# Second layer of a two-layer language-model tower: projections and output side moved in the step, causal zeroing after the exponential on GpSimd

## Chip, cores and metric

One core of a Trainium2 chip. The metric is the device time of one execution in microseconds (us), a median of runs.

## What is computed

16 sequences of 256 tokens, model width 256, 16 heads of 16. The second layer, cut from the reference (`_L0_*` before it make `h`):

```python
h = h + _L0_ffn_ref(_layernorm(h, axis=-1), L0_ffn_weight)                 # "tern": ternary weights
h = h + _L1_attn_ref(_layernorm(h, axis=-1), ...)                          # "attn": causal softmax attention
h = h + _L1_ffn_ref(_layernorm(h, axis=-1), L1_ffn_w_freq_real, ...)       # "four": one 256x256 matrix, and a bias
...
q, k, v = (jnp.einsum('bse,hde->bshd', x, W) + b for ...)
mask = jnp.triu(jnp.full((s, s), -jnp.inf, dtype=x.dtype), k=1)
scores = (jnp.einsum('bqhd,bkhd->bhqk', q, k) + mask) * inv_scale
out = jnp.einsum('bhqk,bkhd->bqhd', jax.nn.softmax(scores, axis=-1), v)
```

## The kernel before

The change touches the last of the kernel's blocks (L1266 to L1648), the second layer. It is a software pipeline over the sequences: the loop variable `b` counts steps from -3 to 16, and in a step each engine works on up to five sequences. For sequence b the transposed logits and the weighted values are made; for b+1 the logits (for their row maxima) ; for b+2 the projections, and the split of q and k in three bf16 parts each, which go through memory and come back in another layout; for b+3 the "tern" product and the norm ahead of the attention; for b-1 the attention output, the norm, the "four" product and the store. Nothing reorders the work: each engine's loop (SyncE L1327, GpSimd L1352, ScalarE L1389, VectorE L1476, TensorE L1588) is written out by hand, and engines meet at semaphores.

A step has eight slots u = 0 to 7, one for each pair of heads. In a slot TensorE makes `transposed_logits(b, u)` in PSUM banks 6 and 7, which needs the exponential of the pair before to have been read (`exp_done`), and `logits(b + 1, u)` in banks 4 and 5, which needs the maxima of the pair before (`nmax_done`). Both call `block_logits` (L1526): for each of two heads first a matmul of `mask` with the identity, 256 columns (L1533), which puts -1e30 on the forbidden side of the diagonal blocks, and then three 128x128 blocks of logits on top (L1536). ScalarE takes the exponential into `pT` (L1377, four pairs deep), VectorE the maxima (L1438). After each two pairs `weighted_values(b, g)` (L1560) multiplies `pT` with the values `va`.

Between the slots lie: `features` (L1522: four transposes of the normed `y` into bank 0), `project_features` and `project_tokens` for q, k, v, "tern" and "four" (four matmuls each: L386, L394), `heads_to_tokens` (L457: eight transposes of `xT` into banks 1 and 2) and `maxima_to_rows` (L1578: the maxima as rows, which SyncE sends through memory into two rows of the stack, the "shift", L1310). A norm is `ln_statistics` on VectorE (L354), `ln_rstd` on GpSimd (L362: add, then power -0.5), `ln_scale` on VectorE (L368). `split` (L1455) on VectorE makes the second and third part of q (a = 0) or k (a = 1) with three subtractions:

```python
dve.tensor_tensor(parts[:, a, 1], q32[:, a], parts[:, a, 0], ALU.subtract).then_inc(split_step, 1)
dve.tensor_tensor(rest[:, a], q32[:, a], parts[:, a, 0], ALU.subtract).then_inc(split_step, 1)
dve.tensor_tensor(parts[:, a, 2], rest[:, a], parts[:, a, 1], ALU.subtract).then_inc(done, 1)
```

`attention_out` (L463) divides by the denominators and adds to `h`; `res` (one tile) takes `h` plus bias (L1499), the "four" product (L1505), and is stored to `out` (L1343).

## Time and profile before

| | |
|---|---|
| median of 3 runs | 1847.3 us (1846.58 to 1850.87) |
| the profiled execution's own time | 1842.0 us |
| its span, first to last instruction | 1840.2 us |
| mean granted TensorE clock over the span (share of 2.4 GHz) | 0.955 |
| busy share: TensorE / VectorE / ScalarE / GpSimd | 89% / 68% / 59% / 28% |
| second layer, from its first norm to the end | about 1338 to 1840 us of the span |
| TensorE / VectorE / ScalarE / GpSimd busy in 1460 to 1760 us | 266.7 / 234.3 / 144.5 / 43.5 of 300 us |

A busy time is what the profile counts of an engine's instructions; the waits are told by what ended them. In the rows below an instruction of TensorE starts while its forerunner still drains, so what one costs is read from start to start.

### The profile page before, as it was taken

How to read it: one execution, taken by the hardware profiler on the slowest of the kernel's cores; microseconds unless marked ns; L12 is line 12 of the kernel's file. 1: busy time of each engine (PE TensorE's matmuls, PEld its weight loads, DVE VectorE, ACT ScalarE, POOL GpSimd, SP SyncE). 2: the span in 40 equal slices, each digit the busy share in tenths (PEclk: the TensorE clock that was granted, in tenths of full speed). 3: DMA queues.
4: the chain of work that ended last, by engine and by line, in shares of the span. 5: the costliest groups of instructions: out<-in, count | busy, mean ns of one | idle time of the engine just before them, and what ended most of it. 6: DMA issues, size and time to landing. Idle time of an engine off the chain costs nothing. (4 is left out here: it accounts for less than half of the span.)

```text
span 1840.2 us, 41543 instructions
## 1 busy us (share of the span) xinstructions
PE 1635.8 (89%) x15606; PEld 1456.7 (79%) x15606; DVE 1256.8 (68%) x3683; ACT 1089.5 (59%) x2728; POOL 524.3 (28%) x1048
## 2 busy tenths in 40 slices
PE   6767766999999999999999999999957988988986
PEld 6656655999999999999999999999846777777764
DVE  4468865776677677667757766776655877877864
ACT  2478864756766675676667576666713544544543
POOL 1468851223222222322222222323210111111110
PEclk9888987999999999999999999999977999999999
DMA  5579876123303312330331233030023343343340
GB/s 155 140 209 256 242 224 185 35 61 93 82 14 93 94 35 61 93 88 8 92 94 29 67 92 71 26 76 3 1 69 121 104 141 111 117 151 118 122 138 19
DMA packets 100543, 180.96 MB, mean 98 GB/s; under 512 B 16109, under 2 KB 78829, under 8 KB 92493
## 3 DMA queue, kind: packets, MB, share of 16 engines
q1 hardware_dynamic: 99910, 176.73, 34.3%
q8 instruction: 123, 2.02, 0.5%
q10 hardware_dynamic: 432, 1.57, 0.2%
q14 instruction: 78, 0.64, 0.1%
HBM read 111.01 MB, written 78.25 MB: 103 GB/s over the span
## 5 line engine op out<-in xcount | busy, mean ns | idle before, releaser
L965 POOL TENSOR_TENSOR ya<-ey,e 128x32 f32<-128x32 f32 x768 | 284.8, 382 | 751.8 <-ACT e L1002 747.0
L1222 PE MATMUL ps<-ey 128*128 128x144 f32 x3072 | 414.9, 288 | 3.0 <-DVE ey L1096 2.7
L1222 PEld LDWEIGHTS ps<-ey 128*128 128x128 f32 x3072 | 387.4, 190 | 13.7 <-DVE ey L1096 13.0
L1002 ACT ACTIVATE e<-ps 128x288 f32<-128x288 f32 x768 | 296.9, 419 | 143.1 <-PE ps L1222 110.0
L1246 PE MATMUL ps<-gu,e 128*128 128x144 f32 x2560 | 346.5, 289 | 0.4 <-DVE gu L1084 0.4
L1246 PEld LDWEIGHTS ps<-gu,e 128*128 128x128 f32 x2560 | 322.6, 190 | 10.0 <-issue 9.3
L1015 ACT ACTIVATE ey<-ps 128x288 f32<-128x288 f32 x640 | 248.7, 411 | 99.2 <-PE ps L1246 69.2
L1084 DVE SCALAR_TENSOR_TENSOR gu<-ey,e 128x256 f32<-128x256 f32 x640 | 270.0, 422 | 0.0
L1096 DVE SCALAR_TENSOR_TENSOR ey<-ey,ya 128x32 f32<-128x32 f32 x640 | 115.2, 189 | 190.2 <-ACT ey L1015 172.3
L1081 DVE SCALAR_TENSOR_TENSOR gu<-e,ey 128x32 f32<-128x32 f32 x768 | 158.9, 211 | 81.0 <-ACT e L1002 76.7
L1533 PE MATMUL ps<-mask,identb 128*128 128x256 bf16 x512 | 144.8, 283 | 41.3 <-DVE nmax L1438 15.1
L1438 DVE TENSOR_REDUCE nmax<-ps 128x6 f32<-128x768 f32 x128 | 121.9, 952 | 64.3 <-PE ps L1536 64.1
L364 POOL TENSOR_TENSOR rstd<-mv,half 128x2 f32<-128x2 f32 x64 | 22.4, 350 | 435.9 <-DVE mv L360 435.9
L1377 ACT ACTIVATE pT<-ps 128x768 f32<-128x768 f32 x128 | 104.2, 814 | 66.4 <-PE ps L1536 66.4
L636 ACT ACTIVATE expo<-ps,nmax 128x128 f32<-128x128 f32 x256 | 91.0, 419 | 19.4 <-DVE nmax L678 19.3
L1533 PEld LDWEIGHTS ps<-mask,identb 128*128 128x128 bf16 x512 | 50.7, 99 | 62.7 <-DVE nmax L1438 22.5
L1071 DVE SCALAR_TENSOR_TENSOR ey<-ps,minv,ident 128x256 f32<-128x256 f32 x128 | 60.9, 475 | 36.4 <-PE ps L1212 36.4
L974 ACT ACTIVATE p<-ps 128x1024 f32<-128x1024 f32 x64 | 65.7, 1026 | 31.4 <-PE ps L1145 31.2
L378 PE MATMUL ps<-ident,y 128*128 128x128 f32 x256 | 46.1, 309 | 42.5 <-DVE y L371 42.5
L386 PE MATMUL ps<-yT,wq 128*128 128x256 f32 x256 | 77.8, 457 | 3.4 <-ACT yT L655 2.7
L1212 PE MATMUL ps<-k2n 128*128 128x144 f32 x512 | 76.4, 293 | 0.8 <-DVE k2n L1043 0.8
L1034 DVE TENSOR_REDUCE nmaxn<-ps 128x8 f32<-128x1024 f32 x60 | 73.1, 1218 | 0.0
(182 smaller groups left out, 2972.3 us busy)
## 6 DMA issues: line engine op xcount, KB each, us to landing
k_scratch<-expo SPq DMA_DIRECT2D x16, 1024.0 KB, 4.7
k2n<-k_scratch SPq DMA_DIRECT2D x16, 1024.0 KB, 11.4
qstk<-tok_parts SPq DMA_DIRECT2D x16, 768.0 KB, 5.4
kstk<-tok_parts SPq DMA_DIRECT2D x16, 768.0 KB, 8.2
tok_parts<-partsb SPq DMA_DIRECT2D x32, 384.0 KB, 2.6
tok_parts<-partsb SPq DMA_DIRECT2D x32, 256.0 KB, 2.9
tok_parts<-tok_parts SPq DMA_DIRECT2D x28, 256.0 KB, 6.9
tok_parts<-partsa SPq DMA_DIRECT2D x18, 384.0 KB, 2.9
```

The lines of the kernel that those rows point to most:

```text
L636: last = act.activation(expo[b % EXPS][:, i, :], bank(4 + i // J)[:, (i % J) * M:(i % J + 1) * M], ACT.Exp, bias=nmax[:, i:i + 1], accum_o ...
L965: pool.tensor_tensor(ya[:, a], ey[:, a, :, P:EW], e2[:, a, :, P:EW], ALU.add).then_inc(ya_done, 1)
L1002: act.activation(e2[:, a], prod(a)[:, :, 0:EW], ACT.Copy).then_inc(sq_act, 1)
L1015: act.activation(ey[:, a], prod(a)[:, :, 0:EW], ACT.Copy, scale=0.25).then_inc(cu_act, 1)
L1081: last = dve.scalar_tensor_tensor(gu[:, a, :, P:EW], e2[:, a, :, P:EW], 0.25, ey[:, a, :, P:EW], ALU.mult, ALU.add)
L1084: last = dve.scalar_tensor_tensor(gu[:, a, :, 0:P], ey[:, a, :, 0:P], 3.0, e2[:, a, :, 0:P], ALU.mult, ALU.add)
L1096: dve.scalar_tensor_tensor(ey[:, a, :, P:EW], ey[:, a, :, P:EW], 4.0, ya[:, a], ALU.mult, ALU.add).then_inc(cu_dve, 1)
L1222: last = pe.matmul(prod(a)[:, i, 0:EW], ey[:, a, i, 0:P], ey[:, a, i, :], start=True, stop=True)
L1246: last = pe.matmul(prod(a)[:, i, 0:EW], e2[:, a, i, 0:P], gu[:, a, i, :], start=True, stop=True)
L1377: act.activation(pT[:, u % DEEP], st_banks[:, :, 0:W3], ACT.Exp, scale=0.25).then_inc(exp_done, 1)
L1438: dve.tensor_reduce(nmax[:, :, 2 * u:2 * u + 2].rearrange("p c j -> p j c"), s_banks[:, :, 0:W3].rearrange("p j (c n) -> p j c n", c=3), a ...
L1533: pe.matmul(out[:, 0:2 * P], identb[:], mask[:, int(transposed), :], start=True, stop=False)
```

## The change

- The mask of the transposed logits is no longer added by a matmul. The exponential is taken of the bare logits, and a new GpSimd instruction for each pair, `affine_select` on the two diagonal blocks of `pT` (128 partitions x 2 x 256 values, in place), writes zeros; the weighted values wait for it (`causal_done`). The logits for the maxima keep their mask matmuls. `mask` has half its size.
- The projections of k and v, the "four" features and product, and the "tern" features and product are issued earlier (k in slot 1, v in slot 2, "four" product in slot 3, "tern" product in slot 4).
- The output side runs a step later: `attention_out`, norm, "four" product, `res` and store are for b-2, with one step more at the end (b = 17). The head transposes are still for b-1 but in slot 5, and there are two `xT` tiles in turn. The "four" product goes to bank 0.
- The second part of q and k is a bf16 copy of `rest` on ScalarE (`second_part`); VectorE makes `rest` (`remainder`) and the third part (`third_part`).
- The statistics of "four" and "tern" are taken together, with the aggregation behind other work; each kind of norm has its own small tiles. `h` plus bias into `res` moves to GpSimd (`output_bias`), which waits there for the store of the sequence before.
- SyncE issues the load of the first half of the stack ahead of `shift(b + 1, 0)` instead of behind it.

The diff, cut to its core:

```diff
@@ -1332,15 +1337,14 @@
                 store_groups(sp, tok_parts[1][c, 0], parts[:, 0], Q_PARTS, parts_stored)
                 sp.wait_ge(k_parts, c + 1)
                 store_groups(sp, tok_parts[1][c, 1], parts[:, 1], K_PARTS, parts_stored)
-            shift(b + 1, 0)
-            if has(c):
                 if has(b):
                     sp.wait_ge(st_ps, b * PR + PR // 2)
                 sp.wait_ge(parts_stored, c * STORES + STORES)
                 load_half(c, 0)
-            if has(b - 1):
-                sp.wait_ge(res_done, b)
-                sp.dma_start(t["out"][b - 1].rearrange("(t p) d -> p t d", p=P), res[:]).then_inc(stored, 16)
+            shift(b + 1, 0)
+            if has(b - 2):
+                sp.wait_ge(res_done, b - 1)
+                sp.dma_start(t["out"][b - 2].rearrange("(t p) d -> p t d", p=P), res[:]).then_inc(stored, 16)
             if has(c):
                 if has(b):
                     sp.wait_ge(st_ps, b * PR + PR)
...
+        def causal(b, u):
+
+            if has(b):
+                pool.wait_ge(exp_done, b * PR + u + 1)
+                diagonal = pT[:, u % DEEP, :, 0:2 * P].rearrange("p j (c q) -> p j c q", c=NT)
+                pool.affine_select(diagonal, diagonal, pattern=[[0, 2], [0, NT], [1, P]],
+                                   compare_op=ALU.is_ge, fill=0.0, base=0,
+                                   channel_multiplier=-1).then_inc(causal_done, 1)
...
+            if has(c):
+                q, n = turn[kind, c], KINDS.index(kind)
...
+        def output_bias(c):
+
+            if has(c):
+                pool.wait_ge(h_done, c + 1)
+                if has(c - 1):
+                    pool.wait_ge(stored, c * 16)
+                pool.tensor_tensor(res[:], h[:, c * NT:(c + 1) * NT, :],
+                                   bf[:].unsqueeze(1).to_broadcast([P, NT, D]), ALU.add).then_inc(bias_done, 1)
+
+        for b in STEPS:
+            causal(b, 0)
+            value_bias(b)
+            causal(b, 1)
+            output_bias(b - 2)
+            causal(b, 2)
+            root("four", b - 2)
+            root("tern", b + 3)
+            for u in range(3, 6):
+                causal(b, u)
+            root("attn", b + 3)
+            causal(b, 6)
+            causal(b, 7)
...
+
+        def second_part(c, a):
+
+            if has(c):
+                act.wait_ge(rest_done, 2 * c + a + 1)
+                act.activation(parts[:, a, 1], rest[:, a], ACT.Copy).then_inc(second_done, 1)
 
...
+            second_part(c, 0)
             if has(c):
                 act.wait_ge(k_ps, c + 1)
                 copy_qk(act, 1, q32, parts, k_done, (1,), (0, 1))
-            exponentials(b, 3)
-            if has(c):
                 act.wait_ge(v_ps, c + 1)
                 if has(c - 1):
                     act.wait_ge(va_done, c * NT)
                 act.activation(vst[:].rearrange("p t d -> p (t d)"), bank(2), ACT.Copy).then_inc(v_done, 1)
-            copy_yT("four", b - 1)
+            copy_yT("four", b - 2)
+            exponentials(b, 3)
+            second_part(c, 1)
             exponentials(b, 4)
             copy_xT(b, 1)
+            copy_yT("tern", b + 3)
             copy_nrow(b + 1, 0)
-            copy_yT("tern", b + 3)
             exponentials(b, 5)
...
             if has(c):
                 dve.wait_ge(copied, c * 2 + 2)
-                dve.tensor_tensor(parts[:, a, 1], q32[:, a], parts[:, a, 0], ALU.subtract).then_inc(split_step, 1)
-                dve.tensor_tensor(rest[:, a], q32[:, a], parts[:, a, 0], ALU.subtract).then_inc(split_step, 1)
-                dve.wait_ge(split_step, c * 4 + 2 * a + 2)
+                if has(c - 1):
+                    dve.wait_ge((q_parts, k_parts)[a], c)
+                dve.tensor_tensor(rest[:, a], q32[:, a], parts[:, a, 0], ALU.subtract).then_inc(rest_done, 1)
+
+        def third_part(c, a, done):
+
+            if has(c):
+                dve.wait_ge(second_done, 2 * c + a + 1)
                 dve.tensor_tensor(parts[:, a, 2], rest[:, a], parts[:, a, 1], ALU.subtract).then_inc(done, 1)
 
...
+            c = b + 2
+            both = [r for r in (("four", b - 2), ("tern", b + 3)) if has(r[1])]
             maxima(b + 1, 0)
-            if has(b - 1):
-                attention_out(dve, b - 1, 1, xo_ps, out_step, h_done)
-            maxima(b + 1, 1)
-            if has(b - 1):
-                dve.wait_ge(h_done, b)
-                statistics("four", b - 1)
+            if has(b - 2):
+                attention_out(dve, b - 2, 1, xo_ps, out_step, h_done)
+                dve.wait_ge(h_done, b - 1)
+            carried(b + 1, 1)
+            for r in both:
+                statistics(*r)
+            if both:
+                dve.wait_ge(ln_step, (turn[both[-1]] + 1) * NT)
+                if has(c):
+                    remainder(c, 0, q_done)
+                else:
+                    dve.tensor_copy(passed[:, 2:3], half[:, 2:3])
+                for r in both:
+                    aggregate(*r)
+            elif has(c):
+                remainder(c, 0, q_done)
             maxima(b + 1, 2)
-            scale("four", b - 1)
-            statistics("tern", b + 3)
+            scale("four", b - 2)
+            third_part(c, 0, q_parts)
+            remainder(c, 1, k_done)
             maxima(b + 1, 3)
-            split(b + 2, 0, q_done, q_parts)
+            third_part(c, 1, k_parts)
             scale("tern", b + 3)
             if b == STEPS[0]:
                 clear_tiles()
+            maxima_parts(b + 1, 0)
+            if has(b - 2):
+                dve.wait_ge(bias_done, b - 1)
+                dve.wait_ge(four_ps, b - 1)
+                dve.tensor_tensor(res[:], res[:], bank(0).rearrange("p (t d) -> p t d", t=NT),
+                                  ALU.add).then_inc(res_done, 1)
             maxima(b + 1, 4)
-            split(b + 2, 1, k_done, k_parts)
-            maxima_parts(b + 1, 0)
-            if has(b - 1):
-
-                if has(b - 2):
-                    dve.wait_ge(stored, (b - 1) * 16)
-                dve.tensor_tensor(res[:], h[:, (b - 1) * NT:b * NT, :],
-                                  bf[:].unsqueeze(1).to_broadcast([P, NT, D]), ALU.add).then_inc(bias_done, 1)
-            maxima(b + 1, 5)
-            if has(b - 1):
-                dve.wait_ge(bias_done, b)
-                dve.wait_ge(four_ps, b)
-                dve.tensor_tensor(res[:], res[:], bank(1).rearrange("p (t d) -> p t d", t=NT),
-                                  ALU.add).then_inc(res_done, 1)
             if has(b + 3):
...
+            carried(b + 1, 5)
+            if has(b + 3):
                 statistics("attn", b + 3)
+                dve.wait_ge(ln_step, (turn["attn", b + 3] + 1) * NT)
+                dve.tensor_copy(passed[:, 3:4], half[:, 3:4])
+                aggregate("attn", b + 3)
...
                 out = banks[:, j, :]
-                pe.matmul(out[:, 0:2 * P], identb[:], mask[:, int(transposed), :], start=True, stop=False)
+                if not transposed:
+                    pe.matmul(out[:, 0:2 * P], identb[:], mask[:], start=True, stop=False)
...
-                                     right[rows, 2 * u + j, r * P:(r + 1) * P], start=False, stop=n == 2)
+                                     right[rows, 2 * u + j, r * P:(r + 1) * P],
+                                     start=transposed, stop=transposed or n == 2)
...
-                pe.wait_ge(exp_done, b * PR + 2 * g + 2)
+                pe.wait_ge(causal_done, b * PR + 2 * g + 2)
...
             transposed_logits(b, 0)
             weighted_values(b - 1, 3)
+            if has(c):
+                features("attn", c)
             logits(b + 1, 0)
             if has(c):
-                features("attn", c)
+                pe.wait_ge(yT_done, turn["attn", c] + 1)
+                project_features(pe, 0, wq[1]).then_inc(q_ps, 1)
             transposed_logits(b, 1)
             maxima_to_rows(b, 1)
-            if has(b - 1):
-                pe.wait_ge(xT_done, b * G)
+            logits(b + 1, 1)
+            if has(c):
                 if has(b - 2):
-                    pe.wait_ge(res_done, b - 1)
-                heads_to_tokens(pe, 1, xo_ps)
-            logits(b + 1, 1)
-            if has(c):
-                pe.wait_ge(yT_done, turn["attn", c] + 1)
-                project_features(pe, 0, wq[1]).then_inc(q_ps, 1)
+                    pe.wait_ge(h_done, b - 1)
+                if has(c - 1):
+                    pe.wait_ge(k_done, c * 2)
+                project_features(pe, 1, wk[1]).then_inc(k_ps, 1)
             transposed_logits(b, 2)
             weighted_values(b, 0)
             logits(b + 1, 2)
+                pe.wait_ge(ffn_done, c + 1)
+                project_tokens(pe, 2, wv[1]).then_inc(v_ps, 1)
+            if has(b - 2):
+                if has(c):
+                    pe.wait_ge(q_done, c * 2 + 2)
+                features("four", b - 2)
...
+            if has(b - 2):
+                pe.wait_ge(yT_done, turn["four", b - 2] + 1)
+                project_tokens(pe, 0, wf).then_inc(four_ps, 1)
...
             if has(b + 3):
                 if has(c):
                     pe.wait_ge(q_done, c * 2 + 2)
+                if has(b - 2):
+                    pe.wait_ge(res_done, b - 1)
                 features("tern", b + 3)
-            logits(b + 1, 5)
-            transposed_logits(b, 6)
+            maxima_to_rows(b + 1, 0)
+            logits(b + 1, 4)
             if has(b + 3):
                 pe.wait_ge(yT_done, turn["tern", b + 3] + 1)
                 if has(c):
                     pe.wait_ge(v_done, c + 1)
                 project_tokens(pe, 2, wt).then_inc(ffn_ps, 1)
+            transposed_logits(b, 5)
+            logits(b + 1, 5)
+            if has(b - 1):
+                pe.wait_ge(xT_done, b * G)
+                if has(c):
+                    pe.wait_ge(k_done, c * 2 + 2)
+                    pe.wait_ge(v_done, c + 1)
+                if has(b + 3):
+                    pe.wait_ge(ffn_done, b + 4)
+                if has(b - 2):
+                    pe.wait_ge(h_done, b - 1)
+                heads_to_output(b - 1)
+            transposed_logits(b, 6)
             weighted_values(b, 2)
```

What the hand-written loops issue, as far as it moved, at three places. First TensorE in a step in the middle, around the "four" product (`yT,wf`) and the "tern" features and product (`ident,y` and `wt,yT`); L1533/L1536 are the logits, L1573/L1575 the weighted values, L1586 the maxima as rows. Before:

```order
L394 MATMUL ps<-wf,yT 128x256 x4
L1533 MATMUL ps<-mask,identb 128x256
L1536 MATMUL ps<-qstkb,kstkb 128x128 x3
L1533 MATMUL ps<-mask,identb 128x256
L1536 MATMUL ps<-qstkb,kstkb 128x128 x3
L1586 MATMUL ps<-identb,npad 128x128
L378 MATMUL ps<-ident,y 128x128 x4
L1533 MATMUL ps<-mask,identb 128x256
L1536 MATMUL ps<-kstk,qstk 128x128 x3
L1533 MATMUL ps<-mask,identb 128x256
```

After (L1619/L1622 logits, L1660/L1662 weighted values, L1673 maxima as rows); the rows with x6 are transposed logits, now without a mask:

```order
L394 MATMUL ps<-wf,yT 128x256 x4
L1622 MATMUL ps<-qstkb,kstkb 128x128 x6
L1660 MATMUL ps<-pT,va 32x256 x4
L1662 MATMUL ps<-pT,va 32x128 x4
L378 MATMUL ps<-ident,y 128x128 x4
L1673 MATMUL ps<-identb,npad 128x128
L1619 MATMUL ps<-mask,identb 128x256
L1622 MATMUL ps<-kstk,qstk 128x128 x3
L1619 MATMUL ps<-mask,identb 128x256
L1622 MATMUL ps<-kstk,qstk 128x128 x3
```

The "tern" features stood a slot and more after the "four" product, behind the maxima; now they stand directly behind the weighted values that follow it, and write the bank in which the "four" product lies.

Second, VectorE from the maxima of pair 3 to those of pair 4, before:

```order
L1438 TENSOR_REDUCE nmax<-ps 128x2x3
L1459 TENSOR_TENSOR partsb<-q32b,partsb 128x512
L1460 TENSOR_TENSOR restb<-q32b,partsb 128x512
L1462 TENSOR_TENSOR partsb<-restb,partsb 128x512
L371 TENSOR_SCALAR y<-h,mv,rstd 128x256 x2
L1438 TENSOR_REDUCE nmax<-ps 128x2x3
```

After (L1489 maxima, L1537 third part, L1522 norm, L1545 to L1549 maxima in parts, L1584 `res`):

```order
L1489 TENSOR_REDUCE nmax<-ps 128x2x3
L1537 TENSOR_TENSOR partsb<-restb,partsb 128x512
L1522 TENSOR_SCALAR y<-h,mv,rstd 128x256 x2
L1545 TENSOR_TENSOR nmax<-nmax 128x8
L1547 CAST npad<-nmax 128x2x8
L1549 TENSOR_TENSOR npad<-nmax,npad 128x2x8
L1584 TENSOR_TENSOR res<-res,ps 128x512
L1489 TENSOR_REDUCE nmax<-ps 128x2x3
```

`res` plus the "four" product and the parts of the maxima now stand ahead of pair 4's maxima; the split of q is no longer there.

Third, GpSimd in one whole step. Before (a step from the values' bias L1361 on):

```order
L1361 TENSOR_TENSOR va<-vst,bv 128x16x16 x2
L364 TENSOR_TENSOR rstd<-mv,half 128x2
L366 TENSOR_TENSOR rstd<-rstd,half 128x2
L364 TENSOR_TENSOR rstd<-mv,half 128x2
L366 TENSOR_TENSOR rstd<-rstd,half 128x2
L364 TENSOR_TENSOR rstd<-mv,half 128x2
L366 TENSOR_TENSOR rstd<-rstd,half 128x2
```

After:

```order
L1373 AFFINE_SELECT pT<-pT 128x2x256
L1392 TENSOR_TENSOR res<-h,bf 128x512
L1373 AFFINE_SELECT pT<-pT 128x2x256
L1382 TENSOR_TENSOR rstd<-mv,half 128x2
L1384 TENSOR_TENSOR rstd<-rstd,half 128x2
L1382 TENSOR_TENSOR rstd<-mv,half 128x2
L1384 TENSOR_TENSOR rstd<-rstd,half 128x2
L1373 AFFINE_SELECT pT<-pT 128x2x256 x3
L1382 TENSOR_TENSOR rstd<-mv,half 128x2
L1384 TENSOR_TENSOR rstd<-rstd,half 128x2
L1373 AFFINE_SELECT pT<-pT 128x2x256 x3
```

Eight instructions were a step's work; now the zeroing of eight pairs and the output bias stand between them, and the roots of "four" and "tern" behind that of pair 2.

## Rows read from the trace of the kernel before

**Rows 1.** TensorE's waits, 1460 to 1760 us: who waited for whom, us in total, times, longest.

```profile
PE ps L1586 <- DVE npad L1474: 12.5, 11, 1.1
PE ps L1533 <- ACT pT L1377: 9.1, 11, 0.8
PE ps L1533 <- DVE nmax L1438: 9.0, 11, 0.8
```

**Rows 2.** Chain of work that ended last: start us, us, what.

```profile
1431.39 0.88 PE ps L460 x8
...
1598.59 0.88 PE ps L460 x8
...
1625.71 0.88 PE ps L460 x8
...
1789.52 1.64 PE ps L460 x8
...
1822.91 0.82 ACT pT L1377
...
1833.03 3.79 PE ps L394 x8
1836.92 0.69 DVE res L1505
```

**Rows 3.** TensorE in order of time: start us, us, engine, line, operation, tiles.

```profile
1602.30 0.64 PE L1573 MATMUL ps<-pT,va 128*32 128x256 f32 x8
...
1603.09 0.28 PE L1533 MATMUL ps<-mask,identb 128*128 128x256 bf16 x1
...
1603.66 1.95 PE L386 MATMUL ps<-yT,wk 128*128 128x256 f32 x8
1605.45 0.27 PE L1533 MATMUL ps<-mask,identb 128*128 128x256 bf16 x1
1605.56 0.33 PE L1536 MATMUL ps<-qstkb,kstkb 98*128 98x128 bf16 x3
```

**Rows 4.** VectorE in order of time, the same step.

```profile
1609.57 0.73 DVE L371 TENSOR_SCALAR y<-h,mv,rstd 128x256 f32<-128x256 f32 x2
...
1613.19 0.69 DVE L1462 TENSOR_TENSOR partsb<-restb,partsb 128x512 bf16<-128x512 f32 x1
1613.80 0.16 DVE L1470 TENSOR_TENSOR nmax<-nmax 128x8 f32<-128x8 f32 x1
...
1614.30 0.68 DVE L1499 TENSOR_TENSOR res<-h,bf 128x512 f32<-128x512 f32 x1
...
1616.64 0.68 DVE L1505 TENSOR_TENSOR res<-res,ps 128x512 f32<-128x512 f32 x1
...
1620.93 0.92 DVE L1438 TENSOR_REDUCE nmax<-ps 128x6 f32<-128x768 f32 x1
```

**Rows 5.** GpSimd in order of time, the same step.

```profile
1621.36 0.69 POOL L366 TENSOR_TENSOR rstd<-rstd,half 128x2 f32<-128x2 f32 x1
```

**Rows 6.** GpSimd's 128x512 work of the first layer, by line: ns min/median/max.

```profile
L611 POOL CAST lmparts<-lm x16: 611/611/1417, 61.6 to 244.8; 128x512 bf16<-128x512 f32 x16
...
L616 POOL TENSOR_TENSOR lmparts<-lmrest,lmparts x16: 1152/1157/2014, 64.6 to 249.5; 128x512 bf16<-128x512 f32 x16
```

**Rows 7.** GpSimd, then VectorE, in order of time at 1368 us.

```profile
1367.79 1.45 POOL L1361 TENSOR_TENSOR va<-vst,bv 128x256 f32<-128x256 f32 x2
...
1367.94 1.46 DVE L371 TENSOR_SCALAR y<-h,mv,rstd 128x256 f32<-128x256 f32 x2 [1.15 <-POOL rstd L366]
```

**Rows 8.** SyncE's DMA issues in order of time, the same step.

```profile
1618.50 0.82 SPq L1323 DMA_DIRECT2D kstkb<-tok_parts  x1
```

**Rows 9.** DMA issues, 1460 to 1760 us: KB each, median us to landing.

```profile
kstk<-tok_parts SPq DMA_DIRECT2D x12, 384.0 KB, 5.6
...
out<-res SPq DMA_DIRECT2D x11, 256.0 KB, 5.1
shift<-nrow SPq DMA_DIRECT2D x22, 8.0 KB, 2.3
```

95 lines of the change are left out of this document (52 added, 43 removed).

## The prediction, made before the changed kernel ran

> **What bounds the kernel now.** I read the busy times by stretch first, then TensorE's waits, then the chain of waits. In the second layer's middle TensorE is busy for 89% of the time and VectorE for 78%, so TensorE's work and its few waits set the length of a step. The chain passes the head transposes once in each step: a step without trouble takes 1625.71 - 1598.59 = 27.12 us, and the 13 from 1431.39 to 1789.52 take 27.55 on average [rows 2]; the difference, 0.43, is a handful of steps in which TensorE waited for the stack's load. Three waits come in every step: 12.5/11 = 1.14 us for the maxima in parts, 9.1/11 = 0.83 for an exponential, 9.0/11 = 0.82 for maxima [rows 1]. So TensorE's own work is 27.12 - 2.79 = 24.33 us.
>
> **The change, part by part. 1, the mask.** From the start of a mask matmul to that of the blocks behind it is 0.11 us [rows 3]. Sixteen in each step are gone: 16 x 0.11 = 1.76, which leaves 22.57 us of TensorE in a step. A pair's transposed logits now take 0.56 - 0.22 = 0.34, a pair of logits 1603.66 - 1603.09 = 0.57, a projection 1.79, the weighted values 0.79 and a gap of 0.09, so 0.88 [rows 3], the head transposes 0.88 [rows 2].
>
> **2, what the mask becomes.** One zeroing on GpSimd for each pair, 128x512 values. The trace has no such instruction. Its nearest rows are GpSimd's cast of 128x512 with one input, 0.61 us, and its subtraction of the same size with two, 1.16 [rows 6]. The zeroing has one input but has a comparison to make, so I take the middle, 0.89, and keep both ends; by the disturbed maxima of the same rows, 1.42 and 2.01, it can also cost more. The Trainium skill ("GPSIMD Engine Reference", Performance pitfalls for Q7 kernels) says that a loop of compare and select costs about 2.03 cycles for an element and 1.03 when unrolled twice. At its 1.2 GHz that is an estimate of 0.44 to 0.87 us for 512; by it the sum would lie at or below mine, and no run here shows it yet.
>
> **3, the new waits in a step.** From the end of a pair's transposed logits the weighted values can start only after 0.20 + 0.81 (exponential) + 0.10 + 0.89 + 0.05 = 2.05 us; the handovers of 0.05 to 0.2 are estimates from neighbouring starts, as in the rows that I show, and 0.81 is what ScalarE needs for a pair (its row in the chain has 0.82 [rows 2]). Against each I set what TensorE has in between.
> - "Four" features: behind the exponential and zeroing of pair 2 GpSimd makes the root (0.20 + 0.08 + 0.69 = 0.97 [rows 5] with the add ahead of it), then VectorE the norm (0.73 [rows 4]): 2.05 + 0.97 + 0.10 + 0.73 + 0.05 = 3.90. TensorE has the values, logits and a projection, 0.88 + 0.57 + 1.79 = 3.24. Wait 0.66, and 0.2 because the root of "tern" follows at once and disturbs the norm (below): **0.86**.
> - "Tern" features: they write the bank of the "four" product, so they wait for `res`. VectorE from the end of pair 3's logits: 0.21 + 0.92 (maxima) + 0.61 (third part) + 0.73 (norm) + 0.50 (maxima in parts) + 0.68 (`res`) + 0.05 = 3.70 [rows 4]. The third part has two inputs in SBUF and comes while pair 3 is zeroed: 0.55 more. TensorE has 1.79 + 0.34 + 0.88 = 3.01. Wait **1.24**; the maxima in parts were late by 1.14 at this place before, so this takes the place of that wait.
> - Weighted values of pairs 4 and 5: 2.05 against logits, head transposes and transposed logits, 0.57 + 0.88 + 0.34 = 1.79: **0.26**.
> - Logits of pair 7 behind the maxima of pair 6: as before, **0.82**.
> - Weighted values of pairs 6 and 7: 2.05 against 0.82 + 0.57 + 0.34: **0.32**.
> - For the other meetings at the shared port: **0.30**, from below.
>
> The port: VectorE's norm of two tiles takes 0.73 us alone [rows 4] and took 1.46 beside two additions of GpSimd, which themselves were not slowed (1.45 for two) [rows 7]; elsewhere GpSimd was the one to be held, its cast by 1.42 - 0.61 = 0.81 [rows 6]. GpSimd's work in a step rises from some 4 us to 4 + 8 x 0.89 + 1.16 = 12.3, nearly half of the step, and VectorE has two remainders, two third parts, six norm tiles and one addition to `h` in it that can meet it. The Trainium skill ("SBUF — State Buffer", Who interferes with whom) says that the shared port pair is an exclusive lock for the whole instruction, taken by whoever is first. By that each meeting costs the later one the whole rest; the trace agrees here, 1.46 for 0.73.
>
> Step: 22.57 + 3.80 = 26.37. VectorE's own work falls (no second subtraction, no bias, tiny copies merged: about 2 us of 21), so it sets nothing but the two places named.
>
> **4, the stack's load.** Third part to load: the last k part is ready at 1613.88, the load that TensorE waits for is issued at 1618.50 [rows 4, 8] and lands 5.6 later [rows 9], just when it is needed. In the new order the third part of k comes near 15.3 us after the step's start instead of 18.5, and nothing of the shift stands ahead of the load. That gives the load over 3 us to spare, so the 0.43 should go; but the shift's small transfers now stand behind the load's in the queue. I keep half, 0.21: step 26.58, or 0.97 less than 27.55. Thirteen steps: **-12.6 us**.
>
> **5, the ends.** In step 1 there is no "four" work any more (product and features, some 2.2, and its wait of 0.86), while the "tern" features, with less ahead of them, wait 1.1 longer: **-2.0**. Step 0 gains the masks but pays the waits: **-0.5**. Steps 14 and 15 have no projections to hide the zeroing, but no masks either: by the same handovers 18.9 us for 19.6 and 16.4 for 16.9: **-1.0**. The end itself gets longer. Before, 1837.61 - 1823.73 = 13.9 us lie between the last exponential and the last `res` [rows 2]. Now both of the last sequences' "four" products come behind it, one after the other: zeroing 1.0; bias 1.15, since GpSimd has it ahead of the root; root 1.0; norm 0.8; transposes and copy 1.8; product 2.8 (between 1.79 and the 3.79 at the lower clock [rows 2]); `res` 0.9; the store, 3.0 (an estimate: 2.3 for the small one and 5.1 for this one beside other transfers [rows 9]), for which the last bias waits, and behind that bias stands the last root in GpSimd's queue; then 1.2 + 1.0 + 0.8 + 1.9 + 3.8 + 0.8. Together 21.95: **+8.0**. The half-size mask and its cast at the start are hidden behind other loads: 0. The copies on ScalarE, 4 x about 0.5 less what VectorE's were, lie in its idle third.
>
> **Sum**: -12.6 - 2.0 - 0.5 - 1.0 + 8.0 = -8.1 against the profiled execution's 1842.0, so 1833.9; the median of the runs lies 5.3 above that execution, so I forecast **1839 us**. A measurement of this kernel can tell 0.3%, 5.5 us, from no change.
>
> The sum hangs on the zeroing's price: three waits take all of it and the fourth some 0.6, 3.6 us for each us, times 14 steps, and 5 at the end: 55. So the change breaks even at 0.89 + 8.1/55 = 1.04 us.
>
> **Rivals.**
> - *TensorE nearly without waits.* The zeroing costs 0.61 and the port hurts nobody: -15 from the price, and -13 for the 0.55, 0.2 and 0.3 of contention, most of it. About 1813. For it: VectorE has more room. Against it: rows 7. Chance 0.12.
> - *The zeroing is dear, slower than before.* GpSimd's instruction takes 1.42, as the held cast did, on the way from exponential to weighted values: 0.53 x 55 - 8 = +21, 1868 us; it decides from 1.04 on. At 2.0 it is 1892. For it: a comparison for each element, four-dimensional access, the port. Chance 0.26.
> - *The shift behind the load.* The shift's row store waits in the queue for the load: issued near 20.6 us into the step, landing with the load at 25.2, then 2.3 for the way back [rows 9]: the next step's first transposed logits at 27.5 instead of 26.4, of which the wait for the values hides 0.3. +0.8 in 13 steps, +10: 1849. For it: the order of issue. Against it: the store before came 2.3 after its issue though 768 KB stood ahead. Chance 0.15.
> - *Nothing comes of it*: waits and tail eat the gain within 5.5 us (zeroing at 0.95 to 1.14). Beside the shift's case, chance 0.10.
> - My forecast, a gain of 6 to 20 us: 0.37. Its own range is 1826 to 1841.
>
> **How the numbers follow.** Faster: the first rival and the forecast's case, 0.49. Same: nothing comes of it and most of the shift's case, 0.19. Slower: the dear zeroing and the rest of the shift's case, 0.32. The range leaves out the worst of the dear case and the very best: 1815 to 1866.
>
> **What would show it.** In the changed kernel's profile: the mask matmuls half as many (512 to 256); the zeroing's mean near 0.9; VectorE's third part and norms with maxima well above their minimum; TensorE waiting for the norm ahead of the "four" features (0.9), for `res` ahead of the "tern" features (1.2), for the zeroing twice (0.3 each); head transposes every 26.4 us; no wait for the stack's load; from the last exponential to the last `res` some 22 us. I am wrong if the zeroing lies outside 0.6 to 1.16, if TensorE waits for the shift, or if the steps are under 25 us.

## The result, and the profile after

Median 1826.8 us (1823.5 to 1830.5, 4 runs) against 1846.9 for the kernel before on the same chip: ratio 0.9873, 95% interval 0.9852 to 0.9894, so 20 us faster. Forecast were 1839 us, a gain of 8. The profiled execution took 1827.4 us, span 1825.7.

TensorE's waits from 1460 to 1760 us, as [rows 1] has them of before:

```profile
PE ps L1619 <- DVE nmax L1489: 9.3, 13, 0.7
PE ps L378 <- issue: 6.9, 11, 0.6
PE ps L1622 <- DMA qstk<-shift: 3.9, 3, 2.5
PE ps L1622 <- DMA qstkb<-shift: 3.3, 3, 1.3
PE ps L378 <- DVE y L1522: 3.0, 12, 0.3
```

The waits for the maxima in parts and for the exponential are gone. The maxima of pair 6 still hold TensorE by 0.7 us. The line "issue" is the wait ahead of the "tern" features, for `res`, 0.63 in each step; the last line is the wait for the norm ahead of the "four" features, 0.25. New are the two lines of the shift: 7.2 us in six waits.

The chain of waits, which passes the head transposes once in each step, as [rows 2] has it of before:

```profile
1548.76 1.06 PE ps L1679 x8
...
1573.91 1.06 PE ps L1679 x8
...
1598.97 1.06 PE ps L1679 x8
...
1624.04 1.06 PE ps L1679 x8
```

A step without trouble takes 25.07 us (1624.04 - 1598.97), against 27.12. It is the same to 0.01 us wherever nothing disturbs it, which makes it a precise measure for the experiments: I call it the clean step below.

TensorE in order of time in the step at 1590 us, only the rows that show an idle time of their own (in brackets, with what ended it):

```profile
1577.82 0.28 PE L1619 MATMUL ps<-mask,identb 128*128 128x256 bf16 x1 [0.72 <-DVE nmax L1489]
...
1589.62 0.63 PE L378 MATMUL ps<-ident,y 128*128 128x128 f32 x4 [0.25 <-DVE y L1522]
...
1594.68 0.63 PE L378 MATMUL ps<-ident,y 128*128 128x128 f32 x4 [0.63 <-issue]
```

VectorE in the same step, where `res` ends, 1593.90 + 0.68, is what the last of these waited for; the third part ahead of it was not held:

```profile
1592.13 0.70 DVE L1537 TENSOR_TENSOR partsb<-restb,partsb 128x512 bf16<-128x512 f32 x1
...
1593.90 0.68 DVE L1584 TENSOR_TENSOR res<-res,ps 128x512 f32<-128x512 f32 x1
```

The new instruction, by its line (ns, min/median/max):

```profile
L1373 POOL TENSOR_SCALAR_AFFINE_SELECT pT<-pT x128: 635/638/897, 1403.1 to 1801.4; 128x512 f32<-128x512 f32 x128
```

It takes 0.64 us, next to the one-input cast of [rows 6] and not to the middle that was taken. This lies in the range 0.44 to 0.87 that the estimate from the Trainium skill ("GPSIMD Engine Reference", Performance pitfalls for Q7 kernels) gave.

From the end of the last exponential, 1801.31, to the end of the last `res`, 1823.09, are 21.8 us, forecast 21.95, before 13.9. The chain of waits there:

```profile
1802.02 1.23 POOL res L1392
1803.25 0.16 POOL rstd L1382
...
1804.29 0.75 DVE y L1522 x2
...
1805.08 1.13 PE ps L378 x4
...
1806.88 3.62 PE ps L394 x8
...
1811.32 2.18 DMA out<-res
...
1813.63 1.26 POOL res L1392
...
1818.51 3.79 PE ps L394 x8
...
1822.40 0.69 DVE res L1584
```

Where the 17.5 us of the second layer went, by its own length in the two profiled executions (first statistics of a norm to last `res`: 500.0 before, 482.5 after): up to the first exponential +0.5, first to last exponential 424.9 to 399.1, so -25.8, the end +7.9. The first layer, in which nothing was changed but a mask's size, ended 2.9 us later in the execution after: such differences come and go between kernels here, and are why I compare clean steps and stretches beside medians. The profiled executions differ by only 14.6 us (1842.0 and 1827.4), the medians by 20, because the profiled execution of before lay 5 us under its median and the one after did not.

### The profile page after: what moved, and what is told of

Its sections match the earlier page's. It is cut to its first block and busy times, and to the rows that moved or that the text cites. A ratio compares the mean times of both kernels' runs of the same rounds, so it can differ in the third digit from the quotient of the medians.

```text
span 1825.7 us, 41223 instructions
## 1 busy us (share of the span) xinstructions
PE 1616.6 (89%) x15350; PEld 1431.7 (78%) x15350; DVE 1223.6 (67%) x3570; ACT 1108.6 (61%) x2760; POOL 623.8 (34%) x1192
## 5 line engine op out<-in xcount | busy, mean ns | idle before, releaser
L1489 DVE TENSOR_REDUCE nmax<-ps 128x6 f32<-128x768 f32 x128 | 122.4, 956 | 92.9 <-PE ps L1622 92.8
L1373 POOL TENSOR_SCALAR_AFFINE_SELECT pT<-pT 128x512 f32<-128x512 f32 x128 | 82.0, 640 | 228.3 <-ACT pT L1419 228.2
L378 PEld LDWEIGHTS ps<-ident,y 128*128 128x128 f32 x256 | 30.1, 154 | 88.8 <-issue 36.5
L386 PE MATMUL ps<-yT,wq 128*128 128x256 f32 x256 | 82.2, 477 | 5.7 <-ACT yT L655 3.4
L1619 PE MATMUL ps<-mask,identb 128*128 128x256 bf16 x256 | 72.0, 281 | 15.5 <-DVE nmax L1489 15.5
```

The source lines that it names most:

```text
L378: last = pe.transpose(bank(0)[:, k * L + i * P:k * L + (i + 1) * P], y[:, i, k * P:(k + 1) * P], ident[:])
L386: last = pe.matmul(bank(out)[:, a * L:(a + 1) * L], w[:, k, a * P:(a + 1) * P], yT[:, k, :], start=k == 0, stop=k == NK - 1)
L1489: dve.tensor_reduce(nmax[:, :, 2 * u:2 * u + 2].rearrange("p c j -> p j c"), s_banks[:, :, 0:W3].rearrange("p j (c n) -> p j c n", c=3), a ...
```

## The experiments

The ratios are against the kernel before on the same chip; medians of different kernels were partly measured on different chips. All step numbers are the distance of head transposes in undisturbed steps. `sf` in a name means: built on shift_first, whose clean steps are the changed kernel's, without its disturbances.

### What each moved piece of work is worth

**masks_back**: the mask matmuls are back, and GpSimd zeroes nothing.

```diff
-                            if not transposed:
-                                pe.matmul(out[:, 0:2 * P], identb[:], mask[:], start=True, stop=False)
+                            pe.matmul(out[:, 0:2 * P], identb[:], mask[:, int(transposed), :], start=True, stop=False)
...
-                            pe.wait_ge(causal_done, b * PR + 2 * g + 2)
+                            pe.wait_ge(exp_done, b * PR + 2 * g + 2)
```

> The changed kernel with the mask matmuls of the transposed logits back and no zeroing on GpSimd; all else stays. Theory 1 (the masks are worth their TensorE time in the new order, 0.11 us each): the step grows from 25.1 to about 26.6 us (1.76 less the 0.25 us wait ahead of the four features), 14 steps, some 20 us slower than the changed kernel, about the time of the kernel before. Theory 2 (other waits take over most of what the masks gave back, and the gain is the new order's): under 10 us slower than the changed kernel, so still clearly faster than before.

Ratio 0.9921 (0.9896 to 0.9947), median 1832.5; clean step 25.72:

```profile
1604.55 1.06 PE L1674 MATMUL ps<-ident,xT 128*128 128x128 f32 x8
...
1630.27 1.06 PE L1674 MATMUL ps<-ident,xTb 128*128 128x128 f32 x8
```

So zeroing in place of the masks is worth 0.65 us a step, not 1.76. TensorE's waits show where most of the rest went: with the masks back the wait for `res` is 0.31 (3.4 us in 11 steps) for 0.63, that for the maxima 0.49 for 0.72, that for the norm is gone, together 0.80 of the 1.11. This is theory 2. No run took away the masks without adding the zeroing, so what the masks alone are worth is not shown.

**select_only**: the masks' replacement alone, in the old order; GpSimd's roots stand between the zeroings, all else is the kernel before.

> The kernel before with one part of the change alone: mask matmuls of the transposed logits replaced by the zeroing on GpSimd, GpSimd's loop interleaved with it; the order of all other engines as before. Theory 1 (masks are worth their time in any order): 1.76 us a step, 25 us faster than the kernel before, less some waits for the zeroing. Theory 2 (in the old order the waits for the maxima in parts and for the stack's load take the gain, because they hang on VectorE and the DMAs): under 8 us faster than before; TensorE's waits for npad and for kstk grow.

Ratio 0.9990 (0.9976 to 1.0005): nothing. The clean step is 27.12 us, the same as before, though 1.76 us of TensorE's work are gone. TensorE's idle times in one step, in order of time:

```profile
1612.90 0.23 PE L1607 MATMUL ps<-identb,npad 128*128 128x128 bf16 x1 [1.68 <-DVE npad L1494]
...
1615.02 0.51 PE L1557 MATMUL ps<-qstkb,kstkb 98*128 98x128 bf16 x6 [0.83 <-ACT pT L1397]
...
1620.15 0.28 PE L1554 MATMUL ps<-mask,identb 128*128 128x256 bf16 x1 [1.05 <-DVE nmax L1458]
...
1622.29 0.28 PE L1554 MATMUL ps<-mask,identb 128*128 128x256 bf16 x1 [0.28 <-DVE nmax L1458]
...
1624.24 0.23 PE L1607 MATMUL ps<-identb,npad 128*128 128x128 bf16 x1 [0.45 <-DVE npad L1494]
```

For the maxima in parts TensorE now waits 1.68 + 0.45 = 2.13 where it was 1.14, for maxima 1.33 where it was 0.82: 1.5 of the 1.76 us are found in these lines. This is theory 2.

**sf_split_on_dve**, **sf_bias_on_dve**, **sf_order_alone**: the other two pieces back on VectorE, one by one, and then both with the masks back.

```diff
-                            act.activation(parts[:, a, 1], rest[:, a], ACT.Copy).then_inc(second_done, 1)
+                            dve.tensor_tensor(parts[:, a, 1], q32[:, a], parts[:, a, 0], ALU.subtract).then_inc(second_done, 1)
...
-                            pool.tensor_tensor(res[:], h[:, c * NT:(c + 1) * NT, :],
+                            dve.tensor_tensor(res[:], h[:, (b - 2) * NT:(b - 1) * NT, :],
```

> shift_first (clean step 25.07) with the second part of q and k made on VectorE again, by a second subtraction next to the remainder, none on ScalarE. VectorE gets 1.3 us more in a step. Theory 1 (VectorE is on the path only from pair 3's maxima to res, where nothing of this is added, since the second remainder comes before): the step grows by under 0.3 us. Theory 2 (VectorE's load as such sets the step): by 0.6 to 1.3 us, 9 to 18 in all.

Clean step 25.48, +0.41: between the two theories. All of it is one wait, that for the norm ahead of the "four" features, 0.66 for 0.25; the wait ahead of the "tern" features stays 0.63. The second subtraction of q is under way when GpSimd begins the zeroing of pair 2, which then takes 1.04 us for 0.64, and the root of "four" stands behind it:

```profile
1654.60 0.69 DVE L1532 TENSOR_TENSOR partsb<-q32b,partsb 128x512 bf16<-128x512 f32 x1
...
1654.74 1.04 POOL L1374 TENSOR_SCALAR_AFFINE_SELECT pT<-pT 128x512 f32<-128x512 f32 x1 [0.98 <-ACT pT L1420]
...
1657.71 0.63 PE L378 MATMUL ps<-ident,y 128*128 128x128 f32 x4 [0.66 <-DVE y L1522]
```

So this 0.41 is a meeting at the shared port, on the path of the step. The same subtraction also pushes back the aggregation for which the root waits; by the rows that alone would have cost some 0.2 (an estimate from the starts). Ratio 0.9815 (0.9796 to 0.9835), which can't be told from shift_first's: between the first exponential and the first head transposes this kernel needed 6 us less (the latter 99.3 us after the first statistics, for 105.2), which one execution each doesn't explain.

> shift_first with h plus bias on VectorE, right ahead of res plus the four product, as a part of the path on which the tern features wait for res. Theory 1 (that path is bound: TensorE waits there 0.63 us for res): 0.65 us more in each step, 25.7, 9 us in all, less some 2 at the end where GpSimd no longer has it ahead of the root. Theory 2 (there is slack): no change in the step.

Clean step 25.79, +0.72, which is theory 1. TensorE's wait ahead of the "tern" features is 14.9 us in 11 steps, 1.35 for 0.63. Ratio 0.9847 (0.9824 to 0.9870).

> The new order (with the shift first) with the three moves of work undone at once: masks by matmul, second part of q and k on VectorE, h plus bias on VectorE. Theory 1 (the gain is mostly VectorE's and TensorE's relief; each undone alone cost 0.65, 0.41 and 0.72 us a step, and they add up): the clean step is 25.07 + 1.78 = 26.85 us, near the 27.13 of before. Theory 2 (the new order is what shortens the step, and any two of the three hide behind the third): 25.8 to 26.2 us.

Clean step 26.77, which is theory 1. The three nearly add up, 0.65 + 0.41 + 0.72 = 1.78 for 1.70, though here nothing is zeroed on GpSimd and the subtraction's share, 0.33 at the same wait, comes from the later aggregation. Ratio 0.9876 (0.9834 to 0.9917), though the step is only 0.35 shorter than before: with the shift first no step is disturbed, steps 12 and 13 and the last two are short, and these make up the rest. In the whole time, then, the new order with the shift first gives as much as the changed kernel, with none of the three moves of work. The moves on top of it take 15.7 us off the stretch from first to last exponential (407.4 to 391.7) and put 4.4 on the end (17.3 to 21.7).

**old_order_parts**: all three pieces moved, in the old order.

> The kernel before with all three moves of work (zeroing on GpSimd, second part on ScalarE, h plus bias on GpSimd) and its old order of slots. Theory 1: the old order's step is bound by VectorE from pair 3's maxima to the maxima in parts (split of q, norm, maxima, split of k), which these moves shorten by two subtractions, 1.3 us: the step is 25.7 to 26.2 us and the tail stays short, so it is about as fast as the change. Theory 2 (the old order wastes the time by its waits on the exponential, the maxima and the stack's load): the step stays above 26.6.

Between the theories, nearer to the second: clean steps of 26.5 us, ratio 0.9965 (0.9942 to 0.9987). TensorE waits for the zeroing 1.0 us a step, for maxima 1.0, for an exponential 0.8, and 11.1 us in 290 for the stack's load:

```profile
PE ps L1569 <- DVE nmax L1472: 11.0, 12, 1.0
PE ps L1609 <- POOL pT L1357: 10.6, 11, 1.0
PE ps L1572 <- ACT pT L1403: 9.1, 11, 0.8
PE ps L1569 <- DMA kstkb<-tok_parts: 5.6, 4, 2.3
PE ps L1569 <- DMA kstk<-tok_parts: 5.5, 4, 2.0
```

So from the 27.12 of before: the moves alone give 0.6, the order alone 0.35, both together 2.05. The order makes room for what the moves free.

**select_rows_later**: select_only with the maxima as rows a slot later on TensorE.

> select_only (the kernel before with the zeroing in place of half the masks, clean step 27.12 us as before) with the maxima as rows a slot later on TensorE: behind the tern features and the logits of pair 5 instead of ahead of both. Theory 1 (in the old order the wait for the maxima in parts, 1.2 us a step, took what the masks gave back): the step falls to about 26 us. Theory 2 (VectorE's own chain through pair 4's maxima, both splits and the norm closes the cycle, wherever the rows stand): it stays near 27.1 and another wait for VectorE takes its place.

For the step theory 1 holds: 26.39 to 26.45 where clean, the wait for the maxima in parts down from 1.68 to 0.68. But the rows feed the shift, and the old queue has the load behind the shift: eight of the 13 steps took 27.5 us and more, with 9.1 us of waits for the stack's load, and the kernel is no faster, ratio 0.9992 (0.9974 to 1.0009).

### The price of the zeroing, and of the port

**select_twice**: each zeroing issued twice in a row.

> The changed kernel with every zeroing issued twice, one behind the other (the second changes nothing), so 1.3 us where 0.64 stood. Theory 1 (the forecast's slope of 55 us for each us of the zeroing): +35 us against the changed kernel. Theory 2 (the zeroing is on the path only ahead of the four features, the other places have slack): about 0.7 us in 14 steps, and 2 at the end, +10 to +15 us.

Between the theories: slower than the changed kernel by 23 us (medians) to 26 us (ratios). Clean step 27.17, +2.10 for 0.64 us: 3.3 us for each us, or 3.0 if the second zeroing is counted from start to start, 0.71; the forecast reckoned a step by 3.6. Ratio 1.0013 (0.9999 to 1.0027): at twice 0.64 the whole gain is gone. The waits are those that the forecast named: for the norm ahead of "four" 13.4 us in 11 steps, 1.2 for 0.25; for the zeroing 8.1 us in 22 times, where the changed kernel has none in this stretch. In the first of these 0.26 us are the port's: pair 2's first zeroing, now beside a remainder on VectorE, took 0.90. The total is smaller than 35 us because two waits start from slack, and because no step is disturbed by the shift here.

**select_aside**: masks_back with a zeroing of the same size after each exponential on a tile of its own that nobody reads.

> masks_back (no zeroing of the weights, masks by matmul) with a zeroing of the same size after each exponential on a tile that nobody reads and nobody waits for: it measures what GpSimd's work costs by the shared port alone. Theory 1 (the forecast: such meetings cost 0.55 + 0.2 + 0.3 = 1.05 us a step): the clean step grows from 25.72 to about 26.7 us, 15 us in all. Theory 2 (VectorE is delayed now and then, but not where TensorE waits for it): under 0.2 us a step.

Clean step 26.04, +0.32, and TensorE's new wait is for the norm ahead of "four", 3.5 us in 11 steps, the same 0.32: the root stands behind the zeroing in GpSimd's queue here too. By the number this is theory 2, but it doesn't price the port: in its clean steps hardly anything meets, and VectorE's norms (0.73) and the cast of the maxima in parts (0.18) are as short as without a zeroing. In the changed kernel some do meet. The norm ahead of the attention takes 1.12 us for 0.73 beside a zeroing, and the cast 0.57 for 0.18:

```profile
1577.68 1.12 DVE L1522 TENSOR_SCALAR y<-h,mv,rstd 128x256 f32<-128x256 f32 x2
...
1578.02 0.64 POOL L1373 TENSOR_SCALAR_AFFINE_SELECT pT<-pT 128x512 f32<-128x512 f32 x1 [0.48 <-ACT pT L1419]
...
1579.80 0.64 POOL L1373 TENSOR_SCALAR_AFFINE_SELECT pT<-pT 128x512 f32<-128x512 f32 x1 [1.15 <-ACT pT L1419]
1579.90 0.57 DVE L1547 CAST npad<-nmax 128x16 bf16<-128x16 f32 x1
```

TensorE waits for neither there. Ratio 0.9959 (0.9945 to 0.9974).

### The queue behind the load

**shift_first**: one edit in SyncE's loop of the changed kernel.

```diff
-                            if has(b):
-                                sp.wait_ge(st_ps, b * PR + PR // 2)
-                            sp.wait_ge(parts_stored, c * STORES + STORES)
-                            load_half(c, 0)
                         shift(b + 1, 0)
+                        if has(c):
+                            if has(b):
+                                sp.wait_ge(st_ps, b * PR + PR // 2)
+                            sp.wait_ge(parts_stored, c * STORES + STORES)
+                            load_half(c, 0)
```

> The changed kernel with SyncE's order of before: the shift of the next sequence ahead of the first half's load. Theory 1 (the forecast's rival: the shift's small store waits in the queue behind the load and now and then holds TensorE): the waits for the shift (4.7 us in 300) vanish, 5 to 8 us faster than the changed kernel, if the load still lands in time. Theory 2 (the load then comes late again, as in the kernel before): TensorE waits for kstk instead, the same or slower.

Theory 1 holds, with more than expected: ratio 0.9823 (0.9799 to 0.9846), median 1814.9. Ten steps in a row took 25.06 or 25.07 us, no wait for the shift or for the load. In the changed kernel SyncE issues the shift's store, 8 KB, right behind 768 KB of loads, and can send the second half on only when it has landed, here 4.9 us later; TensorE waits for that:

```profile
1521.36 0.42 SPq L1328 DMA_DIRECT2D kstk<-tok_parts  x1
1521.82 0.42 SPq L1319 DMA_DIRECT2D shift<-nrow  x1
1526.70 0.23 SPq L1321 DMA_DIRECT2D qstkb<-shift  x1
...
1528.28 0.51 PE L1622 MATMUL ps<-qstkb,kstkb 98*128 98x128 bf16 x6 [0.90 <-DMA qstkb<-shift]
```

The same store needed 2.3 us in the order of before [rows 9], and mostly 1.3 to 1.6 in this run; in the changed kernel it took 3.9 or more in every step, but TensorE was held only in some. The 13 steps between the first and the fourteenth head transposes are 331.0 us in the changed kernel and 321.7 here: 9.4 us for one misplaced line, most of it in the disturbed steps 9 to 13.

### Two waits and the end

**sf_res_early**: `res` ahead of the maxima in parts.

> shift_first with res plus the four product ahead of the maxima in parts instead of behind them on VectorE. Theory 1 (TensorE's wait of 0.63 us ahead of the tern features is the wait for res): it falls to about 0.1, the step to 24.6 us, 7 us in all. Theory 2 (what ends that wait is the norm of tern, or the maxima in parts hold the next instruction instead): the step stays at 25.07.

The wait of 0.63 is gone, but TensorE waits 0.32 for the maxima in parts a little later. Clean step 24.80, -0.27: about half of what theory 1 gave. Ratio 0.9801 (0.9782 to 0.9821), which can't be told from shift_first's. The load that shift_first put back behind the shift is late once here, as in sf_best: TensorE waits 2.0 and 2.2 us for it.

**sf_tail**: two `res` tiles, GpSimd's bias behind the root at the end.

```diff
                         root("four", b - 2)
+                        if b >= NB:
+                            output_bias(b - 2)
...
+            ress = [sb(f"res{x}", [P, NT, D], F32, tmp) for x in range(2)]
```

> shift_first with two res tiles in turn (so the last bias does not wait for the last but one store) and, in the two steps after the last exponential, GpSimd's root ahead of the bias. From the last exponential to the last res 21.7 us now: theory 1 (bias and store are in the chain of the end): about 17, 4 to 5 us faster than shift_first. Theory 2 (TensorE's four product of the last but one sequence and the low clock set it): under 1.5 us.

It is theory 2 by the number, 21.5 us for 21.7, ratio 0.9814 (0.9775 to 0.9852); but not for its reason. The chain has no bias and no store any more. GpSimd's bias and VectorE's norm now start together, and the norm takes 1.59 us for 0.74; and the attention output of the last sequence, 3 us, which had been hidden by the store, is in the chain:

```profile
1789.98 1.26 POOL L1394 TENSOR_TENSOR res<-h,bf 128x512 f32<-128x512 f32 x1
...
1790.13 1.59 DVE L1527 TENSOR_SCALAR y<-h,mv,rstd 128x256 f32<-128x256 f32 x2 [1.57 <-POOL rstd L1386]
```

**sf_tail_order**: as sf_tail, with the bias behind the norm, and the last head transposes and attention output ahead of the last but one "four" product and `res`.

> shift_first, clean step 25.07, with the end in another order: two res tiles; in the first step after the last logits the head transposes and the attention output of the last sequence ahead of the four product and res of the one before; GpSimd's bias behind the norm it could hold up. Theory 1 (the end's chain is made of order, attention output behind res, and of the port, norms of 1.6 us beside the bias): from the last exponential to the last res 16 to 17 us instead of 21.7, 4 to 5 us faster than shift_first. Theory 2 (TensorE's two products at the low clock, 3.6 and 3.8 us, and the handovers set it): above 20.

Theory 1 holds: 16.5 us from the last exponential to the last `res`, second layer 465.2 us for shift_first's 472.2. Ratio 0.9809 (0.9783 to 0.9834), median 1813.4; by the medians alone it is not told from shift_first.

**sf_best** and **sf_all**: `res` early and the logits of pair 6 ahead of the weighted values, with the end of sf_tail, and of sf_tail_order.

```diff
-                        weighted_values(b, 2)
                         logits(b + 1, 6)
+                        weighted_values(b, 2)
```

> shift_first with res ahead of the maxima in parts, the logits of pair 6 ahead of the weighted values of pairs 4 and 5 (so that pair 7's logits do not wait for pair 6's maxima), and the two edits of the end. Theory 1 (the waits of 0.63 and 0.72 us are each TensorE's own and go): the clean step is 24.1 us, 13 us in the steps and 4 at the end, about 1798 to 1801. Theory 2 (VectorE's cycle takes over): the step stays at 24.8.

> sf_tail_order with res ahead of the maxima in parts and the logits of pair 6 ahead of the weighted values of pairs 4 and 5. Clean step 24.57 as in sf_best, end as in sf_tail_order: if both add up, 0.5 x 13 = 6 us and 4 to 5 us less than shift_first, 1803 to 1806. If the stack's load is late again here (one wait of 2.2 us in sf_best), about 1808.

Clean step 24.57 in both: the 0.72 for pair 6's maxima is gone, but 0.4 for the exponential stands in its place, so that edit is worth 0.23 a step. sf_best 0.9786 (0.9752 to 0.9821), 1811.2, a miss of 10 us, its step between the two theories; sf_all **0.9762** (0.9737 to 0.9787), **1805.0 us**, as expected and the fastest of the study. By the ratios it lies 20 us below the changed kernel, 9 of them from the shift.

## Why the prediction was right or wrong

- **Direction and range** held, the size did not: the gain was 20 us for 8. The step that failed is the sum of TensorE's new waits, 3.80 us a step forecast and 1.60 measured. Of the 2.20 too much, 1.05 were charged for meetings at the port that cost TensorE nothing, and about 0.75 came from a zeroing taken at 0.89 us that took 0.64. On the other side TensorE's own time was put 0.90 too low, so the clean step is 25.07 us for 26.37.
- **How 1.3 us a step become the miss**: thirteen times 1.3 are 17 us. The steps disturbed by the shift took 9.4 back where 0.21 a step, 2.7, had been allowed. That leaves 10, and from first to last exponential the forecast had -16.1 and the profile has -25.8. The first layer, 2.9 us later in the execution after, hides some of it. The last 6 us of the miss in the median are no step of the kernel: the forecast added the 5.3 by which the median of before lay above its profiled execution, and after the change it lay 0.6 below. That the result fell in the stated range, and just in the forecast case's own 1826 to 1841, owes something to the shift's loss standing against the waits' gain: one of the signs of being wrong, TensorE waiting for the shift, did come.
- **The price of the zeroing**: 0.89 taken, 0.64 measured. By the measured slope of 3.0 to 3.3 that is 0.75 to 0.8 of the 1.3. The low end was right; what failed is the choice of the middle because of "a comparison to make". The point of break-even, forecast at 1.04 us, lies near 1.28: two zeroings cost exactly the gain. The 1892 us given for a zeroing of 2.0 is a slip: by the forecast's own slope 1.11 x 55 = 61 us on 1839 are 1900.
- **The port**: 0.55 + 0.2 + 0.3 a step were charged. The 0.55 did not happen: the third part took 0.70, as ever, because the shorter zeroing was all but over when it started. Norm and cast do meet zeroings in the changed kernel (1.12 for 0.73, 0.57 for 0.18), but where TensorE doesn't wait for them. That the lock exists was right (1.59 us for the norm in sf_tail). That it can fall on the path was right too, but not in this kernel: in sf_split_on_dve it does, and there it is GpSimd's zeroing that is held.
- **The waits one by one**, forecast and measured: "four" features 0.86 and 0.25; "tern" features 1.24 and 0.63; weighted values 0.26 and 0.32, both 0 in the steps; maxima of pair 6 0.82 and 0.72. The places ahead of the two features and of pair 7's logits were right, each for its named reason, the bank of the "four" product above all (sf_res_early, sf_bias_on_dve); the two ahead of the weighted values appear only when the zeroing is doubled.
- **The masks, 1.76 us of TensorE a step**: right as work and wrong as a gain. Replaced alone they gave 0 in the old order, and 0.65 in the new. The forecast took them off TensorE's work and then added the new waits by hand.
- **TensorE's own time** came out at 25.07 - 1.60 = 23.47 for 22.57. Most of the 0.9 stands in three pauses too short to be listed. A pair of logits takes 0.57 from start to start; those ahead of the q product take 0.85, ahead of the "tern" product 0.79, and ahead of the head transposes 0.81. The first two are waits for the copy of `yT` (the weight loads ahead of these products waited 0.30 and 0.25 us for it), since only one pair of logits stands between features and product; what the third is stays open:

```profile
1580.30 0.60 ACT L1414 ACTIVATE yT<-ps 128x512 f32<-128x512 f32 x1 [0.17 <-PE ps L378]
...
1580.95 1.99 PE L386 MATMUL ps<-yT,wq 128*128 128x256 f32 x8
...
1595.34 0.60 ACT L1414 ACTIVATE yT<-ps 128x512 f32<-128x512 f32 x1 [0.84 <-PE ps L378]
...
1595.99 1.99 PE L394 MATMUL ps<-wt,yT 128*128 128x256 f32 x8
```

- **VectorE "sets nothing but the two places named"** held: undone alone, the cast on ScalarE costs 0.41 us a step and the bias on GpSimd 0.72, and both costs appear at these two places. What the forecast didn't see is how much they are worth, together more than the masks: it had the copies as work in an idle third.
- **The stack's load and the shift**: half of 0.43 kept as disturbance, 0.15 for the rival that the shift waits behind the load, +10 us. The rival came true, 9.4 us, in the disturbed steps and not in each; the load itself was early as forecast. The argument against it, a store that landed after 2.3 us with 768 KB ahead, was of a store behind other stores; behind loads it took 3.9 to 5.3. With the shift first (shift_first) the gain is 33 us.
- **The end**: +8.0 forecast, +7.9 measured, by the chain that was named. That it fits so closely is in part luck: the first product took 3.6 for 2.8, the store's landing 2.3 for 3.0 and the zeroing 0.7 for 1.0.
- **Step 1, step 0, steps 14 and 15** were not told apart by an experiment.

## What to carry to other kernels

Work taken off the busiest engine is a gain only up to the next wait of the same cycle: select_only took 1.76 us off each step and gained 0, and the same edit after the neighbours had been relieved gained 0.65. So look for the engine that stands between two waits of the busy one, and count its instructions on that stretch, not its busy share. Then compare whole times too: in the steps the moves of work gave 1.70 us and the order 0.35, but over the whole kernel the order with the shift first gave more than the moves. And when the order in a DMA queue changes, ask of each small transfer behind a large one who waits for its landing: here one line's place was worth 9 of the 20 us that the best kernel gained over the change.

## What the runs showed of the hardware

- GpSimd's `affine_select` on 128x512 values in place: 0.64 us, about half of its two-input subtraction of that size.
- An 8 KB store issued behind 768 KB of loads on the same queue landed 4.9 us after its issue (3.9 to 5.3 from step to step), for 2.3 behind stores in the kernel before and 1.3 to 1.6 in most steps of shift_first.
- VectorE's norm of two 128x256 tiles, 0.74 us, took 1.59 beside GpSimd's addition of 128x512, which kept its 1.26. The other way round, GpSimd's zeroing took 1.04 for 0.64 when VectorE's subtraction of 128x512 values had started 0.14 us before it (sf_split_on_dve).
- A pipeline of five engines and a DMA queue repeats its step to 0.01 us when nothing disturbs it, in one execution; between kernels the unchanged first layer differed by up to 5.5 us.
